# Mamba stage of a decoder kernel: delta's softplus ahead of a copy, delta's two products on VectorE, B and C split by TensorE and ScalarE, V padded by ScalarE

## The chip, the cores and the metric

One core of a Trainium2 chip runs the whole program. The metric is the device time of one execution in microseconds (us). Three executions of the kernel before took 3538.15, 3561.35 and 3563.61 us; the median is 3561.35 us.

## The reference, cut to what matters

The model has two decoder layers on 16 sequences of 256 tokens of width 256. Layer 0 is a Mamba block, then a cross attention that uses the logarithm of the softmax, then a mixture of experts. Layer 1 is an attention, a cross attention and another mixture of experts. Only the Mamba block and the cross attention of layer 0 are touched:

```python
xx = silu(conv(x @ in_w.T) + conv_b)                      # u, 512 channels
delta, B, C = split(einsum('bdl,kd->blk', xx, xproj_w))   # rank 16, 16 states, 16 states
delta = softplus(delta @ dt_w.T + dt_b)
h_t = exp(delta_t * A) * h_{t-1} + delta_t * B_t * u_t     # over 256 tokens, for 16 states
y = einsum('bdn,bn->bd', h, C) + u * D
y = y * silu(res); x = layernorm(x + y @ out_w.T)
p = log_softmax(where(mask == 0, -1e9, q k / 4)); x = layernorm(x + (p @ v) @ Wo.T + bo)
```

## The kernel before, in words

The touched code is `first_phase`. A sequence is a batch here. Channels lie on the 128 partitions in four groups, so a tile such as `u`, `delta` or `work` is 128 x (4 x 256). The 16 states of a batch are 16 **steps**. The five instruction streams (TensorE, VectorE, ScalarE, GpSimd, SyncE) are written out one after the other, and each walks the same slots: pass `it` from -1 to 18, and in each pass n from 0 to 15. In a slot each engine does the part of up to four batches: batch `it` is scanned (state n), batch `p = it+1` is prepared (projection, convolution, delta, B and C), batch `m = it-1` gets its output projection and the projections of the attention, batch `a_ = it-2` runs its attention, batch `e = it-3` ends. So 15 passes prepare a batch while another is scanned. The order on an engine is the order of the code in a slot; semaphores alone tie the engines together.

In every step: ScalarE takes `dA = exp(delta*A)` for the next step (L586, four instructions), GpSimd takes `delta*u*B` into `hs` two steps ahead (L712), VectorE scans (L487: `hs = dA*hs + hs` along the tokens) and multiplies by C (L498), TensorE had spread row C of that state over the partitions into bank `CB` (L330) and then adds the four groups of the last step into bank `Y` (L337). Beside it VectorE does two heads of the attention: a maximum each (L508, n below 8) or a product of scores and mask (L513, n from 8). TensorE gives the scores (L289, L290, L298) and multiplies the products by V (L314, after 4 heads); V lies padded with zeros in `Vpad`.

A batch p is prepared as follows. n = 8: `u` by Silu (L659). n = 9: TensorE L385 gives delta's low rank, B and C in bank G, ScalarE copies them to `dbc` (L667). n = 10: VectorE splits B and C into three bf16 parts in `bc3` by five small instructions (L566 to L573), because C is spread by a bf16 matmul. n = 10 and 11: TensorE L394, and ScalarE takes |x| into `delta` and relu(x) into `work` (L678, L679). n = 12: ScalarE copies bank G with `v_neg` of batch m (L641), which waits for TensorE L455, and after it takes Exp and Ln on delta (L683, L685): softplus(x) = relu(x) + ln(1 + exp(-|x|)). n = 13: GpSimd adds relu (L753); ScalarE waits for that, since `work` is then overwritten with u*D (L689, four instructions); GpSimd waits for that and takes u = delta*u (L757). GpSimd's `hs` for step 0 of batch p (in slot n = 14) needs this `u`, and ScalarE's `dA` for it (n = 15) needs `delta`.

GpSimd also pads V at n = 9 (L729, four strided copies) and takes the rests of q and k (L736, L742) and the output bias (L748). Bank G of PSUM serves in turn the projections of p and m, and each user waits until the one before has been read.

Of the kernel before, what the change touches and what calls it, by code (L numbers as in the profile page):

```python
# [8 lines left out]
BF16 = mybir.dt.bfloat16  # L9
# [69 lines left out]
def real(b):  # L79
    return 0 <= b < BATCH  # L80


def program(nc, a, out, scratch_q, scratch_o, scratch_s, scratch_v, scratch_b, scratch_x2, scratch_x2T, scratch_x3,
            scratch_x3T, scratch_x5, sorted_x, sorted_y):
    ctx = ExitStack()
    with ctx:
# [118 lines left out]
        def first_phase():  # L205
# [29 lines left out]
            bc_mid, bc_rest = sb("bc_mid", [32, T], BF16), sb("bc_rest", [32, T])  # L235
# [41 lines left out]
            def tensor_program():  # L277
# [47 lines left out]
                for it, n, g, p, m, a_, e in slots():  # L325

                    if in_scan(g + 1):
                        pe.wait_ge(S("bc"), 4 * ((g + 1) // NS) + 4)
# [52 lines left out]
                    if n == 9 and real(p):  # L381
# [5 lines left out]
                        G.free = S("low"), p + 1  # L387
# [61 lines left out]
                    if n == 12 and real(m):  # L449
# [8 lines left out]
                        G.free = S("v_neg"), m + 1  # L458
                    if n == 7 and real(m):
# [14 lines left out]
            def vector_program():  # L474
                dve.wait_ge(S("raw_dma"), 16)
                nc.vector.tensor_copy(consts[:, :], consts_raw).then_inc(S("consts"), 1)
                dve.wait_ge(S("const_dma"), 32)
                dve.wait_ge(S("mamba_dma"), 144)
# [3 lines left out]
                for it, n, g, p, m, a_, e in slots():  # L482
# [80 lines left out]
                    if n == 10 and real(p):  # L563
                        b3 = bc3[p % 2]
                        dve.wait_ge(S("low"), p + 1)
                        nc.vector.tensor_copy(b3[0:32, :], dbc[0:32, :]).then_inc(S("bc"), 1)  # L566
                        dve.wait_ge(S("bc"), 4 * p + 1)
                        nc.vector.tensor_tensor(bc_rest[:, :], dbc[0:32, :], b3[0:32, :], ALU.subtract).then_inc(S("bc"), 1)
                        dve.wait_ge(S("bc"), 4 * p + 2)
                        nc.vector.tensor_copy(bc_mid[:, :], bc_rest[:, :]).then_inc(S("bc_mid"), 1)  # L570
                        dve.wait_ge(S("bc_mid"), p + 1)
                        nc.vector.tensor_copy(b3[32:64, :], bc_mid[:, :]).then_inc(S("bc"), 1)
                        nc.vector.tensor_tensor(b3[64:96, :], bc_rest[:, :], bc_mid[:, :], ALU.subtract).then_inc(S("bc"), 1)  # L573

            def scalar_program():
# [3 lines left out]
                for it, n, g, p, m, a_, e in slots():  # L579
# [58 lines left out]
                    if n == 12 and real(m):  # L638
                        act.wait_ge(S("neg_v"), m + 1)
                        act.wait_ge(S("attT"), m - 1)  # L640
# [1950 lines left out]
```

## Time and profile before

| what | value |
| --- | --- |
| median of three executions | 3561.35 us (3538.15 to 3563.61) |
| the profiled execution's own time | 3541.97 us |
| its span, first to last instruction | 3540.7 us |
| granted TensorE clock, mean | 0.873 of full speed |
| busy share of the span: PE, PEld, DVE, ACT, POOL | 78%, 54%, 67%, 51%, 40% |

PE is TensorE's matmuls, PEld its weight loads, DVE is VectorE, ACT ScalarE, POOL GpSimd, SPq SyncE's queue. A busy PE is not a PE at its peak: its matmuls are pipelined. The touched phase is about the first 1,700 us of the span, and the scans lie between 63 and 1672 us.

### The profile page before, as it was taken

What the parts mean: (1) busy time and instruction counts of PE and PEld (TensorE: products, weight loads), DVE (VectorE), ACT (ScalarE), POOL (GpSimd) and SP (SyncE); (2) the same over time, 40 slices, a digit from 0 to 9 for tenths busy, and PEclk for the clock granted to TensorE, in tenths of its full rate; (3) what the DMA queues carried; (4) which work ended last, traced back from release to release, by engine and by line L of the source; (5) the groups of instructions that cost most, each with busy time, mean ns of one, the idle gap of its engine ahead of it and who ended that gap; (6) DMA issues with size and microseconds to landing.
All of it is one profiled execution on the core that took longest, in us unless ns stands there. A gap on an engine that the chain in (4) does not pass through costs nothing.

```text
span 3540.7 us, 51112 instructions
## 1 busy us (share of the span) xinstructions
PE 2758.9 (78%) x17814; PEld 1896.2 (54%) x17814; DVE 2388.1 (67%) x3928; ACT 1809.6 (51%) x4193; POOL 1414.2 (40%) x929
## 2 busy tenths in 40 slices
PE   4788898888888888887669935788888888738980
PEld 3345455544445554444348933566666666627980
DVE  3999999989989998998556553445545455523336
ACT  3566666656666665664436452244453444423435
POOL 2565555556555555655103552112122122241006
PEclk8888898989889898898779965899999999869995
DMA  2033331233332223332224344334344443334224
GB/s 76 30 66 63 66 67 44 57 63 66 69 66 64 45 60 63 66 66 51 39 85 129 121 147 134 80 84 101 89 102 99 95 107 73 89 119 129 78 69 139
DMA packets 303743, 288.35 MB, mean 81 GB/s; under 512 B 78244, under 2 KB 274996, under 8 KB 300420
## 3 DMA queue, kind: packets, MB, share of 16 engines
q1 hardware_dynamic: 290534, 249.68, 29.2%
q0 software_dynamic: 12960, 35.41, 3.4%
q8 instruction: 149, 2.44, 0.3%
q14 instruction: 100, 0.82, 0.1%
HBM read 197.70 MB, written 87.29 MB: 80 GB/s over the span
## 4 chain that ended last, share of the span: by engine, by line
PE 48%; DVE 27%; issue 6%; ACT 5%; DMA 3%; POOL 3%; SPq 1%; DVEq 0%; POOLq 0%; ACTq 0%
DVE hs L487 9%; PE bank L337 6%; PE bank L175 3%; PE bank L183 3%; DVE nmaxC L508 3%; DVE hs L498 2%; DVE topX L1866 2%; PE bank L1785 2%; PE bank L2241 2%; PE bank L2243 2%; PE bank L2242 2%; PE bank L1679 1%; DVE probsC L513 1%; PE bank L1660 1%; PE bank L377 1%
## 5 line engine op out<-in xcount | busy, mean ns | idle before, releaser
L712 POOL TENSOR_TENSOR hs<-u,b_all 128x1024 f32<-128x1024 f32 x256 | 607.0, 2371 | 543.9 <-DVE hs L487 339.9
L487 DVE TENSOR_TENSOR_SCAN hs<-dA,hs 128x1024 f32<-128x1024 f32 x256 | 678.1, 2649 | 65.0 <-ACT dA L586 43.8
L337 PE MATMUL bank<-hs,ident 128*128 128x512 f32 x1024 | 577.3, 693 | 2.0 <-DVE hs L498 2.0
L586 ACT ACTIVATE dA<-delta,w_A_log 128x255 f32<-128x255 f32 x1024 | 433.7, 506 | 81.0 <-DVE hs L487 80.7
L595 ACT ACTIVATE bank<-bank,nmaxC 128x256 f32<-128x256 f32 x512 | 228.3, 446 | 333.8 <-DVE nmaxC L508 333.8
L498 DVE TENSOR_TENSOR hs<-hs,bank 128x1024 f32<-128x1024 f32 x256 | 312.5, 1221 | 25.5 <-DVE hs L487 0.5
L337 PEld LDWEIGHTS bank<-hs,ident 128*128 128x128 f32 x1024 | 203.2, 220 | 168.9 <-issue 155.1
L330 PE MATMUL bank<-bc,consts 96*128 96x256 bf16 x256 | 77.1, 302 | 165.6 <-DVE hs L498 165.0
L508 DVE TENSOR_REDUCE nmaxC<-bank 128x2 f32<-128x512 f32 x256 | 165.2, 685 | 52.2 <-PE bank L290 52.1
L513 DVE TENSOR_TENSOR probsC<-bank,keepT 128x512 f32<-128x512 f32 x256 | 164.2, 683 | 31.3 <-PE bank L298 31.0
L1866 DVE TENSOR_REDUCE topX<-bank 128x3 f32<-128x384 f32 x256 | 130.0, 551 | 72.5 <-PE bank L1650 72.3
L2450 POOL DMA_INDIRECT w_raw<-sorted_y,y_index x64 | 63.3, 989 | 258.9 <-DMA sorted_y<-y_tile 239.7
L289 PE MATMUL bank<-k_packed,q_packed 96*128 96x256 bf16 x512 | 133.6, 292 | 17.9 <-DMA k_packed<-scratch_q 10.0
L330 PEld LDWEIGHTS bank<-bc,consts 96*128 96x128 bf16 x256 | 25.4, 100 | 223.1 <-DVE hs L498 136.8
L154 POOL TENSOR_TENSOR rstdG<-rstdG,root 128x2 f32<-128x2 f32 x16 | 11.1, 695 | 331.0 <-DVE rstdG L148 331.0
L1982 ACT ACTIVATE probsX<-bank 128x384 f32<-128x384 f32 x256 | 114.3, 505 | 50.2 <-PE bank L1663 50.2
L1660 PE MATMUL bank<-q_packed,k_packed 96*128 96x256 bf16 (+1 forms) x512 | 121.6, 250 | 21.7 <-ACT probsG L1988 17.6
L365 PE MATMUL bank<-xT_in,w_in_w 128*128 128x256 f32 x512 | 124.9, 388 | 15.2 <-DMA w_out_w<-in_out_wT 12.8
L290 PE MATMUL bank<-hide,consts 128*128 128x256 bf16 x512 | 133.2, 291 | 0.0
L1911 DVE TENSOR_TENSOR attG<-attG,sumG 128x512 f32<-128x512 f32 x16 | 11.1, 692 | 177.4 <-ACT sumG L1993 177.4
L298 PEld LDWEIGHTS bank<-q_packed,k_packed 96*128 96x128 bf16 x512 | 53.0, 109 | 140.3 <-issue 70.4
L2362 DVE COPY y_tile<-bank 128x256 f32<-128x256 f32 x71 | 30.1, 424 | 142.9 <-PE bank L2243 142.9
(463 smaller groups left out, 7625.1 us busy)
## 6 DMA issues: line engine op xcount, KB each, us to landing
b_all<-scratch_b SPq DMA_DIRECT2D x64, 512.0 KB, 3.8
sorted_y<-y_tile SPq DMA_DIRECT2D x141, 128.0 KB, 1.7
scratch_q<-q_parts SPq DMA_DIRECT2D x96, 128.0 KB, 2.0
q_packed<-scratch_q SPq DMA_DIRECT2D x96, 128.0 KB, 4.7
scratch_q<-k_parts SPq DMA_DIRECT2D x96, 128.0 KB, 7.2
k_packed<-scratch_q SPq DMA_DIRECT2D x96, 128.0 KB, 5.2
x_tile<-sorted_x SPq DMA_DIRECT2D x71, 128.0 KB, 2.0
ctxT<-in_ctxT SPq DMA_DIRECT2D x32, 256.0 KB, 6.4
```

The costliest lines, as they stand in the source:

```text
L289: nc.tensor.matmul(dst, q_packed[b % 2][:, h, q * P:(q + 1) * P], k_packed[b % 2][:, h, :], start=True, stop=False)
L290: i = nc.tensor.matmul(dst, identb, hide[b % 2][:, q, :], start=False, stop=True)
L337: i = nc.tensor.matmul(Y[half].t[:, :], ident[:, :], flat(hs[(g - 1) % 3][:, 2 * half:2 * half + 2, :]), start=state == 0, stop=state == N ...
L487: nc.vector.tensor_tensor_scan(flat(h[:, :, :]), flat(dA[g % 2][:, :, :]), flat(h[:, :, :]), 0.0, ALU.mult, ALU.add).then_inc(S("scanned"), 1)
L498: nc.vector.tensor_tensor(h[:, :, :], h[:, :, :], CB[g % 2].t[:, 0:T].unsqueeze(1).broadcast_to([P, DT, T]), ALU.mult).then_inc(S("multipl ...
L508: nc.vector.tensor_reduce(nmax[:, :, j], halves(HB[j % 2].t[:, :]), AX.X, ALU.max, negate=True).then_inc(S("nmax"), 1)
L513: nc.vector.tensor_tensor(probs[(16 * a_ + j) % 7][:, :, :], halves(HB[j % 2].t[:, :]), keepT[a_ % 2][:, :, :], ALU.mult).then_inc(S("prob ...
L586: i = nc.scalar.activation(dA[(g + 1) % 2][:, d, 1:], delta[b % 2][:, d, 1:], ACT.Exp, scale=A[:, d, (g + 1) % NS:(g + 1) % NS + 1])
L595: i = nc.scalar.activation(k.t[:, q * T:(q + 1) * T], k.t[:, q * T:(q + 1) * T], ACT.Exp, bias=nmax[:, q, h:h + 1], accum_out=sums[:, q, h ...
L712: nc.gpsimd.tensor_tensor(hs[(g + 2) % 3][:, :, :], u[b % 2][:, :, :], b_all[:, (g + 2) % 8, :].unsqueeze(1).broadcast_to([P, DT, T]), ALU ...
L1660: nc.tensor.matmul(k.t[:, at:at + n], k_packed[b % 2][:, h, c * P:(c + 1) * P], q_packed[b % 2][:, h, q0:T], start=True, stop=False)
L1866: nc.vector.tensor_reduce(top[s][:, :, at], k.t[:, 0:T + P].rearrange("p (k n) -> p k n", k=3), AX.X, ALU.max, negate=True).then_inc(S("to ...
```

## The change

- The four copies of V into `Vpad` (n = 9) go from GpSimd to ScalarE.
- VectorE's five instructions that split B and C go away. ScalarE copies the first bf16 part straight from bank G, right after `dbc`. In n = 13 and 14 TensorE computes what is left, identity times `dbc` minus the parts so far (one fp32 matmul and one bf16 matmul with a matrix `less` of minus ones on the diagonal), and ScalarE copies it as the next part. The last part is so written at n = 14, not at n = 10.
- relu(x) is written to `xx_pad`, which is free after the convolution, not to `work`. With that u*D no longer waits for delta and moves from n = 13 to n = 11, behind relu and ahead of n = 12.
- In n = 12 ScalarE takes Exp and Ln first and the copy `v_neg` after them.
- The addition of relu and the product delta*u go from GpSimd to VectorE, at the end of n = 13.
- More semaphores are handed on to the phases behind (`retire`), with no other work there.

```diff
-            bc_mid, bc_rest = sb("bc_mid", [32, T], BF16), sb("bc_rest", [32, T])
+            less = sb("less", [64, 32], BF16)
...
# TensorE
-                        pe.wait_ge(S("bc"), 4 * ((g + 1) // NS) + 4)
+                        pe.wait_ge(S("bc"), 3 * ((g + 1) // NS) + 3)
...
-                        G.free = S("low"), p + 1
+                        G.free = S("bc"), 3 * p + 1
...
+                    if n in (13, 14) and real(p):
+                        k = n - 13
+                        pe.wait_ge(S("less"), 2)
+                        pe.wait_ge(S("low"), p + 1)
+                        pe.wait_ge(S("bc"), 3 * p + k + 1)
+                        pe.wait_ge(*G.free)
+                        nc.tensor.matmul(G.t[0:32, 0:T], ident[0:32, 0:32], dbc[0:32, :], start=True, stop=False)
+                        nc.tensor.matmul(G.t[0:32, 0:T], less[0:32 * k + 32, :], bc3[p % 2][0:32 * k + 32, :],
+                                         start=False, stop=True).then_inc(S("bc_less"), 1)
+                        G.free = S("bc"), 3 * p + k + 2
# VectorE
-                    if n == 10 and real(p):
...
-                        nc.vector.tensor_tensor(b3[64:96, :], bc_rest[:, :], bc_mid[:, :], ALU.subtract).then_inc(S("bc"), 1)
+                    if n == 13 and real(p):
+                        dve.wait_ge(S("softplus"), 2 * p + 2)
+                        dve.wait_ge(S("relu"), 4 * p + 4)
+                        nc.vector.tensor_tensor(delta[p % 2][:, :, :], delta[p % 2][:, :, :], xx_pad[:, :, TAPS - 1:], ALU.add).then_inc(S("delta"), 1)
+                        dve.wait_ge(S("delta"), p + 1)
+                        dve.wait_ge(S("skip"), 4 * p + 4)
+                        dve.wait_ge(S("x_proj"), p + 1)
+                        nc.vector.tensor_tensor(u[p % 2][:, :, :], delta[p % 2][:, :, :], u[p % 2][:, :, :], ALU.mult).then_inc(S("du"), 1)
# ScalarE
+                        act.wait_ge(S("delta"), p)          # n = 2 and 3, ahead of xx_pad's copies
...
-                    if n == 12 and real(m):                  # v_neg: moved behind Exp and Ln of n = 12
...
                         nc.scalar.activation(dbc[:, :], G.t[0:2 * NS + RANK, 0:T], ACT.Copy).then_inc(S("low"), 1)
+                        act.wait_ge(S("spread_c"), NS * (p - 1))
+                        nc.scalar.activation(bc3[p % 2][0:32, :], G.t[0:32, 0:T], ACT.Copy).then_inc(S("bc"), 1)
+                    if n == 9 and real(m):
+                        act.wait_ge(S("v_added"), m + 1)
+                        act.wait_ge(S("valued"), 4 * (m - 1))
+                        for c in range(TT):
+                            for odd in range(2):
+                                nc.scalar.activation(Vpad..., V..., ACT.Copy).then_inc(S("v_padded"), 1)
...
-                            nc.scalar.activation(work[p % 2][:, d, :], x, ACT.Relu, bias=dt_b[:, d:d + 1]).then_inc(S("relu"), 1)
+                            act.wait_ge(S("conv"), 2 * p + 2)
+                            nc.scalar.activation(xx_pad[:, d, TAPS - 1:], x, ACT.Relu, bias=dt_b[:, d:d + 1]).then_inc(S("relu"), 1)
...
+                    if n in (13, 14) and real(p):
+                        k = n - 13
+                        act.wait_ge(S("bc_less"), 2 * p + k + 1)
+                        nc.scalar.activation(bc3[p % 2][32 + 32 * k:64 + 32 * k, :], G.t[0:32, 0:T], ACT.Copy).then_inc(S("bc"), 1)
-                    if n == 13 and real(p):
-                        act.wait_ge(S("delta"), p + 1)
+                    if n == 11 and real(p):
+                        act.wait_ge(S("u_silu"), p + 1)
                         for d in range(DT):
                             nc.scalar.activation(work[p % 2][:, d, :], u[p % 2][:, d, :], ACT.Copy, scale=skip_w[:, d:d + 1]).then_inc(S("skip"), 1)
# GpSimd: the copies into Vpad (n = 9) and both products (n = 13) are gone
```

## Rows read from the trace of the kernel before

**Rows 1.** Busy time by stretch: us, then busy us of each engine, clock, DMA.
```profile
63.00:1672.00 1609.00, 1348.91 (x5812) 785.59 (x5813) 1473.55 (x1450) 995.78 (x2540) 936.07 (x464) 0.89 0.28 59
820.00:828.00 8.00, 8.00 (x32) 3.66 (x33) 7.40 (x8) 3.78 (x9) 5.10 (x4) 0.57 0.99 116
828.00:846.00 18.00, 13.08 (x76) 6.61 (x74) 15.09 (x14) 13.43 (x26) 10.97 (x5) 0.96 0.82 164
846.00:853.00 7.00, 4.64 (x9) 1.78 (x9) 6.90 (x5) 2.64 (x7) 4.58 (x3) 0.61 0.00 0
```

**Rows 2.** A group of instructions by line, 336 to 1577 us: count, busy us, mean ns, idle before.
```profile
L498 DVE TENSOR_TENSOR hs<-hs,bank 128x1024 f32<-128x1024 f32 x193 | 235.6, 1221 | 19.2 <-DVE hs L487 0.5
```

**Rows 3.** Waits, 336 to 1577 us: total us, times, longest us.
```profile
ACT v_neg L641 <- PE bank L455: 43.1, 12, 5.6
...
DVE hs L487 <- ACT dA L586: 33.6, 12, 3.7
```

**Rows 4.** VectorE in order of time, steps 10 to 15 of one batch: start, us.
```profile
820.43 1.29 DVE L513 TENSOR_TENSOR probsC<-bank,keepT 128x512 f32<-128x512 f32 x2 [0.49 <-PE bank L298]
821.64 1.04 DVE L566 CAST bc<-dbc 32x256 bf16<-32x256 f32 x1
822.71 1.25 DVE L568 TENSOR_TENSOR bc_rest<-dbc,bc 32x256 f32<-32x256 f32 x1
...
825.97 2.29 DVE L487 TENSOR_TENSOR_SCAN hs<-dA,hs 128x1024 f32<-128x1024 f32 x1
...
838.94 1.28 DVE L513 TENSOR_TENSOR probsC<-bank,keepT 128x512 f32<-128x512 f32 x2
842.72 2.29 DVE L487 TENSOR_TENSOR_SCAN hs<-dA,hs 128x1024 f32<-128x1024 f32 x1 [2.50 <-ACT dA L586]
...
847.45 4.34 DVE L487 TENSOR_TENSOR_SCAN hs<-dA,hs 128x1024 f32<-128x1024 f32 x1
...
854.23 2.28 DVE L487 TENSOR_TENSOR_SCAN hs<-dA,hs 128x1024 f32<-128x1024 f32 x1
```

**Rows 5.** TensorE in order of time, same batch.
```profile
820.00 0.61 PE L298 MATMUL bank<-q_packed,k_packed 96*128 96x256 bf16 x4 [2.47 <-DVE lseTC L503]
...
827.73 0.60 PE L298 MATMUL bank<-q_packed,k_packed 96*128 96x256 bf16 x4
...
846.48 0.37 PE L330 MATMUL bank<-bc,consts 96*128 96x256 bf16 x1 [3.96 <-DVE hs L498]
```

**Rows 6.** ScalarE in order of time, same batch.
```profile
830.86 1.71 ACT L586 ACTIVATE dA<-delta,w_A_log 128x255 f32<-128x255 f32 x4
835.67 0.60 ACT L641 ACTIVATE v_neg<-bank 128x512 f32<-128x512 f32 x1 [3.10 <-PE bank L455]
...
838.52 1.15 ACT L685 ACTIVATE delta<-delta,one 128x1024 f32<-128x1024 f32 x1
...
842.59 1.69 ACT L689 ACTIVATE work<-u,w_D 128x256 f32<-128x256 f32 x4
```

**Rows 7.** GpSimd in order of time, same batch.
```profile
822.50 1.20 POOL L742 TENSOR_TENSOR k_parts<-k_proj,k_parts 128x512 bf16<-128x512 f32 x1
...
837.84 2.36 POOL L712 TENSOR_TENSOR hs<-u,b_all 128x1024 f32<-128x1024 f32 x1 [2.37 <-DVE hs L487]
...
847.30 2.34 POOL L712 TENSOR_TENSOR hs<-u,b_all 128x1024 f32<-128x1024 f32 x1
```

**Rows 8.** The start: ScalarE's Ln, GpSimd's product, VectorE's first scan.
```profile
53.12 1.15 ACT L685 ACTIVATE delta<-delta,one 128x1024 f32<-128x1024 f32 x1
...
58.56 2.34 POOL L757 TENSOR_TENSOR u<-delta,u 128x1024 f32<-128x1024 f32 x1 [1.87 <-issue]
...
63.48 4.34 DVE L487 TENSOR_TENSOR_SCAN hs<-dA,hs 128x1024 f32<-128x1024 f32 x1 [18.71 <-POOL hs L712]
```

**Rows 9.** A batch whose steps 12 and 13 TensorE ran slow: TensorE, VectorE.
```profile
723.02 3.62 PE L337 MATMUL bank<-hs,ident 128*128 128x512 f32 x4
...
738.68 2.29 DVE L487 TENSOR_TENSOR_SCAN hs<-dA,hs 128x1024 f32<-128x1024 f32 x1 [3.71 <-ACT dA L586]
```

More of the change, by code:

```diff
@@ L477, in vector_program @@
                 dve.wait_ge(S("const_dma"), 32)
+                for j in range(2):
+                    nc.vector.tensor_scalar(less[32 * j:32 * j + 32, :], ident[32 * j:32 * j + 32, 32 * j:32 * j + 32], -1.0, None,
+                                            ALU.mult).then_inc(S("less"), 1)
                 dve.wait_ge(S("mamba_dma"), 144)
@@ L637, in scalar_program @@
                         nc.scalar.activation(q_parts[:, 0, :, :], q_proj[:, :, :], ACT.Copy).then_inc(S("q_part"), 1)
-                    if n == 12 and real(m):
-                        act.wait_ge(S("neg_v"), m + 1)
-                        act.wait_ge(S("attT"), m - 1)
-                        nc.scalar.activation(v_neg[m % 2][:, :, :], halves(G.t[:, :]), ACT.Copy).then_inc(S("v_neg"), 1)
                     if n == 7 and real(m):
@@ L685, in scalar_program @@
                         nc.scalar.activation(d, d, ACT.Ln, bias=one[:, 0:1]).then_inc(S("softplus"), 1)
-                    if n == 13 and real(p):
-                        act.wait_ge(S("delta"), p + 1)
+                    if n == 12 and real(m):
+                        act.wait_ge(S("neg_v"), m + 1)
+                        act.wait_ge(S("attT"), m - 1)
+                        nc.scalar.activation(v_neg[m % 2][:, :, :], halves(G.t[:, :]), ACT.Copy).then_inc(S("v_neg"), 1)
+                    if n in (13, 14) and real(p):
[4 more added lines that the diff above has]
+                        act.wait_ge(S("u_silu"), p + 1)
                         for d in range(DT):
@@ L749, in gpsimd_program @@
                                                 ALU.add).then_inc(S("biased"), 1)
-                    if n == 13 and real(p):
-                        pool.wait_ge(S("softplus"), 2 * p + 2)
-                        pool.wait_ge(S("relu"), 4 * p + 4)
-                        nc.gpsimd.tensor_tensor(delta[p % 2][:, :, :], delta[p % 2][:, :, :], work[p % 2][:, :, :], ALU.add).then_inc(S("delta"), 1)
-                        pool.wait_ge(S("delta"), p + 1)
-                        pool.wait_ge(S("skip"), 4 * p + 4)
-                        pool.wait_ge(S("x_proj"), p + 1)
-                        nc.gpsimd.tensor_tensor(u[p % 2][:, :, :], delta[p % 2][:, :, :], u[p % 2][:, :, :], ALU.mult).then_inc(S("du"), 1)
             def sync_program():
@@ L841, in first_phase @@
                     e.wait_ge(S(f"x2_store{i}"), 8 * BATCH)
-            once = ("u_silu gate_silu x_proj low delta du gated out_proj bc_mid x_proj kept_sum neg_v v_neg cols attT "
+            once = ("u_silu gate_silu x_proj low delta du gated out_proj x_proj kept_sum neg_v v_neg cols attT "
                     "o_proj x1_turned x1T q_proj k_proj v_proj v_added")
             retire({name: BATCH for name in set(once.split())})
+            retire({"bc": 3 * BATCH, "bc_less": 2 * BATCH, "less": 2})
             retire({name: STEPS for name in ("spread_c", "multiplied", "summed", "decay", "scanned", "dbu",
                                              "scores1", "scores2", "nmax", "exp1", "probs")})
-            retire({name: 4 * BATCH for name in ("in_proj", "bc", "abs", "relu", "skip", "v_padded", "valued")})
+            retire({name: 4 * BATCH for name in ("in_proj", "abs", "relu", "skip", "v_padded", "valued")})
+            retire({name: BATCH for name in ("biased", "lse_turned", "lseT", "ln_sums", "v_cols", "x2_turned", "x2T", "rstd_a", "rstd_c")})
+            retire({name: 2 * BATCH for name in ("in_pad", "conv", "dt_proj", "res_in", "softplus", "y_taken", "values_lse", "nlse", "masked",
+                                                 "q_biased", "k_biased", "q_part", "k_part", "q_rest", "k_rest")})
+            retire({"ln_a": 8 * BATCH, "ln_c": 8 * BATCH, "conv_out": 4 * BATCH, "negated": 3 * BATCH})
         ROWS = BATCH * TT
```

22 lines of the change are left out of this document (4 added, 18 removed).

## The prediction
> **What bounds the kernel now.** I read the busy time by stretch first. From 63 to 1672 us, where the scans run, VectorE is busy 1474 of 1609 us, TensorE 1349, ScalarE 996, GpSimd 936 [rows 1]. So VectorE sets the pace, TensorE is close behind, and only this phase is touched. Next I followed VectorE through one batch in order of time, and beside it the other engines in the same 35 us. Three things stand out between step 10 and the next batch. First, VectorE goes from its score products (they end at 821.64) to the next scan only at 825.97: 4.33 us for the five small instructions that split B and C [rows 4]. Second, the scan of step 14 starts at 842.72, 2.50 us late, for ScalarE's dA [rows 4]; that dA is late because ScalarE stood 3.10 us for v_neg before it could take Exp and Ln [rows 6]. The waits say that it is so in every batch: 12 waits of 33.6 us for dA, 12 of 43.1 us for v_neg [rows 3]. Third, the scan of step 15 takes 4.34 us and not 2.29, because GpSimd's product for `hs` (847.30 to 849.64) runs then [rows 4, 7]: VectorE gets its turn when GpSimd ends, and 849.64 + 2.2 is the scan's end. That GpSimd product is so late because the one of delta*u stood ahead of it.
>
> **The change, part by part,** on this batch. Names of steps are n.
>
> (a) Split of B and C. VectorE is free at 821.64 for scan 11, 4.33 us sooner. But TensorE is late here: it stood 2.47 us for VectorE's lseT and then works without a break from 820.00, at a granted clock of 0.57, about its lower level of 1.2 GHz [rows 1, 5]. The scores for step 11 start at 827.73 and the first head's are there at about 828.0 [rows 5]. Scan 11 and its multiplication by C need 3.5 us and end at 825.2, so VectorE then waits 2.8 us for TensorE. Scan 12 so starts at 828.0 + 1.2 = 829.2, where it started at 825.97 + 4.73 = 830.7. Gain here **1.5 us**, and 2.8 us are given back to a wait that now hides under the split.
>
> (b) Moved u*D and V's copies, on ScalarE. u*D (four instructions, 1.69 us less overlap, 1.6 [rows 6]) now stands between relu (ends about 830.9) and dA of step 13 (830.86 to 832.5 [rows 6]): dA ends at 834.15. Scan 13 would start at 833.9, so it loses 0.25 us. V's four copies of 128 columns and the first copy of B and C stand in n = 9 ahead of dA for scan 11. No row shows such a copy; the nearest is u*D's, 0.4 us each for 256 columns, which gives 1.6 us as upper end, and half, 0.8, as lower. I take 1.3 plus 0.3. They end at about 817.8, dA at 819.5, and scan 11 wants it at 821.64: nothing, at either end. The first relu and Abs of n = 10 wait for TensorE until 824, so nothing moves there either. The Trainium skill ("ScalarE: Activation LUTs", What ACT_TABLE_LOAD costs) gives 186 ns + 0.833 ns per column for a copy, 93 ns of it overlapped: an estimate of 0.8 us for the four, which changes nothing in the sum.
>
> (c) softplus before v_neg. Exp, table load, Ln now run from 834.15 to 837.6 (3.45 us as between 836.2 and 839.67 [rows 6]); v_neg, waiting no more (TensorE's neg_v is done at 835.6), to 838.1; table load and dA of step 14 another 3.0 to **841.1**, where it was 842.7.
>
> (d) The two products on VectorE. Each reads two f32 tensors of 1024 columns from SBUF. The nearest row is L498, 1.22 us with one operand in PSUM [rows 2]; upper end the scan's 2.29, lower end 1.1. I take 1.2, so 2.4 us more on VectorE per batch. Score products of step 13 end 834.15 + 4.7 = 838.8, Ln is done by then, but GpSimd's product for step 15 starts when scan 13 ends, 836.4, and holds to 838.8 [rows 7]; at most 0.1 us of waiting. delta ends at 840.0, u at 841.1, just when dA is there. So scan 14 starts at 841.1 instead of 842.72: from 829.2 on that is 0.1 us more than before ((842.72 - 830.7) is 12.0, now 11.9 with the 0.25). What stood as a wait is now work.
> Behind the waiting delta product stand scan 14 and everything of VectorE.
> That two-operand products take turns with GpSimd is what the trace shows: bc_rest, 256 columns, took 1.25 us beside GpSimd's 822.50 to 823.70 [rows 4, 7]. The Trainium skill ("GPSIMD Engine Reference", Specifications) says the same of VectorE instructions with two SBUF inputs. By it the work moved to VectorE can stand behind a GpSimd instruction each time; rival 2 prices this.
>
> (e) GpSimd's product for step 0 then starts when scan 14 ends, 843.4, and ends at 845.8, when scan 15 starts. So scan 15 takes 2.3 to 2.4 us: **2.0 us** gained. Scan 0 starts at 850.4 instead of 854.23.
>
> (f) B and C's second and third part. TensorE's pass of n = 13 waits for v_neg (838.1), then two short matmuls, under 1 us; the copy follows dA at 841.4; the second pass follows the values of n = 14, about 842.5; the copy follows dA of step 15, about 843.4. TensorE's spread for step 0 waits for multiplied 14 anyway (844.5). Nothing, with 1.1 us to spare; the cover is that TensorE idles 3.96 us before 846.48 now [rows 5].
>
> Sum: 854.23 - 850.4 = **3.8 us** per ordinary batch. Three passes of the twelve in the waits are slow ones: TensorE at half clock in steps 11 to 13 as well (3.62 us for four sums), and a wait of 3.7 us [rows 3, 9] (9 x 2.5 + 3 x 3.7 = 33.6). There TensorE holds steps 11 and 12 where they were, and (a) gives nothing; (c) and (d) give 0.5, (e) 2.0: **2.5 us**. Before the first scan nothing overlaps. Now Ln ends 54.3, GpSimd's u at 60.9, the first scan at 67.8 [rows 8]. After: u*D ahead of Exp costs 1.6, both products take 2.4, so u is ready at 58.3: **2.6 us**. 15 passes prepare a batch under scans: 12 x 3.8 + 3 x 2.5 + 2.6 = 55.7. That is 3542 - 56 = 3486 us by the profiled execution, and 3561 - 56 = 3505 by the median, which lies 0.5% above it. I forecast 3496, between the two, with a range of its own of 3475 to 3520.
>
> **Rivals.**
> 1. *TensorE keeps its clock.* The idle times ahead of the slow stretches shrink (3.96 us before 846.48 to under 2), and the slow passes may not come back. If steps 10 and 11 ran at the full level too, the 2.8 us given back in (a) stay: 15 x 2.8 = 42, and 3 x (3.8 - 2.5) = 4 from the slow passes. Time 3496 - 46 = **3450**. Against it: the 2.47 us of idle time that comes ahead of 820.00 is untouched.
> 2. *The two engines take turns at the wrong places.* GpSimd's rest of k now starts at 816.1, as scan 10 does; if it goes first, scan 10, lseT and TensorE's stretch are 1.15 us late. And if each product on VectorE waits for a whole GpSimd instruction of 2.36 once more, 15 x (1.15 + 2.36) = 53 of the 56 us are gone: **3525 to 3549**. For it: order between them is decided by tenths of a us.
> 3. *Slower: TensorE drops to its lower clock for all of steps 10 to 15 and becomes the bound.* It has more to do (four short matmuls) and its idle times move. From 820 to 853 it is busy 25.7 us [rows 1]; the middle 13.1 us are at 0.96. At half clock they take 26, in all 39 us against a window of 33 now. 12 x 6 = 72 more than now: **3630**. It decides as soon as TensorE's work in this window is over 33 us. Against it: three passes in twelve have a slow stretch and it is not that long.
> 4. *It does nothing,* since all of it hides behind TensorE, as in (a): about 3550, within rival 2's chance. But in the ordinary batch TensorE idles 3.96 us ahead of step 15 [rows 5], so (e) can't be.
>
> **Numbers.** Forecast 0.52, rival 1 0.15, rival 2 with the smaller versions of the gain 0.25, rival 3 0.08. Beyond 1% (36 us, which is about what can be told from no change here) faster lies under 3526: nearly all of the first two and a tenth of rival 2, 0.67; within 1% 0.25; slower 0.08. The range takes in rivals 1 and 2 and leaves out rival 3: 3445 to 3555 (the last 6 us for the median's own distance from the profiled execution).
>
> **What would show it.** VectorE's scan 11 starts right after the score products, and a wait of 2 to 3 us for the scores of step 11 follows. No wait of ScalarE for L455. delta and u on VectorE 1.2 us each. Scan 15 takes 2.3 to 2.4 us. From the score products of step 10 to scan 0 in an ordinary batch 854.23 - 820.43 = 33.8 us become 30.0. Wrong it would be if the slow TensorE stretches move into steps where it is the bound, or if VectorE waits at n = 13 for Ln.

## The result, and where the time went

The changed kernel took a median of 3541.23 us (20 runs) against 3556.35 us (20 runs): ratio 0.9944, 95% interval 0.9933 to 0.9956, so about 20 us, or 15 us by the medians. A second set gave 0.9921 (0.9895 to 0.9948). It is faster, but by less than 1%: the forecast was 3496 us and 56 us of gain, with 3445 to 3555 as range, and 3475 to 3520 for the forecast's own case without the rivals. The sign and the wide range held, the narrow range did not, and the forecast gain was two to nearly four times the measured 15 to 28 us.

The page of the profile after (first its span, then its part 1: busy us, share, instructions):

```profile
span 3532.7 us, 51274 instructions
...
PE 2791.4 (79%) x17910; PEld 1907.8 (54%) x17910; DVE 2376.7 (67%) x3882; ACT 1838.3 (52%) x4305; POOL 1332.7 (38%) x833
```

GpSimd's busy time falls from 40% to 38%, ScalarE's rises by 29 us, VectorE's falls by 11 us. The two profiled spans differ by 8 us only, but not because the scan phase moved little. A pass is the time from one batch's first scan to the next one's, and the phases, read by the starts of the scans, are:

| us | before | before again (e1) | after | after again (e5) |
| --- | --- | --- | --- | --- |
| first scan | 63.5 | 63.1 | 63.4 | 60.2 |
| passes 0 and 1 | 175.1 | 174.8 | 164.0 | 166.6 |
| mean of passes 2 to 14 | 102.95 | 102.94 | 101.47 | 101.76 |
| scans of pass 15 begin | 1576.9 | 1576.1 | 1546.5 | 1549.6 |
| behind the last V product of the first phase | 1768 | 1784 | 1788 | 1782 |

By the first pair of profiles the scans of pass 15 begin 30 us sooner, by the second pair 26 us. The code behind the first phase is the same but for the semaphores handed on, and took 1768 us in the first profile of before and 1774 to 1791 us in the 17 others of this study: the profile from which the forecast was worked out had a good later part, 16 us shorter than in e1. So the changed kernel's 30 us showed as 8 in the first pair of profiles, and as 20 to 28 in the ratios.

**An ordinary pass came out nearly as forecast.** VectorE of the changed kernel, steps 10 to 15 of pass 3, in order of time (start, us):

```profile
392.67 1.29 DVE L526 TENSOR_TENSOR probsC<-bank,keepT 128x512 f32<-128x512 f32 x2 [0.49 <-PE bank L298]
393.87 3.20 DVE L500 TENSOR_TENSOR_SCAN hs<-dA,hs 128x1024 f32<-128x1024 f32 x1
...
400.33 1.29 DVE L526 TENSOR_TENSOR probsC<-bank,keepT 128x512 f32<-128x512 f32 x2 [1.93 <-PE bank L298]
401.54 3.12 DVE L500 TENSOR_TENSOR_SCAN hs<-dA,hs 128x1024 f32<-128x1024 f32 x1
...
411.82 1.22 DVE L579 TENSOR_TENSOR delta<-delta,xx_pad 128x1024 f32<-128x1024 f32 x1
413.07 1.22 DVE L583 TENSOR_TENSOR u<-delta,u 128x1024 f32<-128x1024 f32 x1
414.21 2.28 DVE L500 TENSOR_TENSOR_SCAN hs<-dA,hs 128x1024 f32<-128x1024 f32 x1
...
418.93 2.28 DVE L500 TENSOR_TENSOR_SCAN hs<-dA,hs 128x1024 f32<-128x1024 f32 x1
...
423.65 2.68 DVE L500 TENSOR_TENSOR_SCAN hs<-dA,hs 128x1024 f32<-128x1024 f32 x1
```

These answer to [rows 4]. Scan 11 follows the score products at once (393.87), a wait of 1.93 us for the scores of step 11 comes behind it, the two products take 1.22 us each, scan 14 (414.21) has no wait, and scan 15 (418.93) takes 2.28 us where it took 4.34. From the scan of step 10 to scan 0 it is 35.4 us (423.65 - 388.26), where it was 38.2 (854.23 - 816.03). That is 2.8 us for the forecast 3.8. Most of the rest is in the second scan row, scan 12: 3.12 us for 2.28, since GpSimd's product for step 13 (400.15 to 402.50) had waited for TensorE's late sums of step 10 and stood in front of it.

**In more than half of the passes it did not.** TensorE's granted clock is at its lower level for longer there, through steps 11 and 12, and TensorE is then the bound. Busy time by stretch of pass 5 (columns as in [rows 1]), then TensorE, VectorE and ScalarE in order of time:

```profile
592.00:601.00 9.00, 7.14 (x28) 3.33 (x29) 7.22 (x7) 4.10 (x11) 7.75 (x4) 0.61 0.83 123
601.00:619.00 18.00, 18.00 (x65) 8.36 (x64) 13.60 (x11) 13.80 (x28) 7.07 (x3) 0.72 0.80 144
...
601.00:611.00 10.00, 10.00 (x31) 4.17 (x33) 6.91 (x7) 6.53 (x17) 4.30 (x2) 0.50 0.94 214
```

```profile
593.86 0.91 PE L298 MATMUL bank<-q_packed,k_packed 96*128 96x256 bf16 x4 [2.46 <-DVE lseTC L516]
...
602.83 1.29 DVE L526 TENSOR_TENSOR probsC<-bank,keepT 128x512 f32<-128x512 f32 x2 [2.83 <-PE bank L298]
...
605.34 3.62 PE L337 MATMUL bank<-hs,ident 128*128 128x512 f32 x4
...
609.43 1.29 DVE L526 TENSOR_TENSOR probsC<-bank,keepT 128x512 f32<-128x512 f32 x2 [1.16 <-PE bank L298]
...
614.04 0.60 ACT L707 ACTIVATE v_neg<-bank 128x512 f32<-128x512 f32 x1 [0.64 <-PE bank L455]
...
616.10 1.29 DVE L526 TENSOR_TENSOR probsC<-bank,keepT 128x512 f32<-128x512 f32 x2 [1.21 <-PE bank L298]
...
620.53 2.29 DVE L500 TENSOR_TENSOR_SCAN hs<-dA,hs 128x1024 f32<-128x1024 f32 x1
```

TensorE is busy all 18 us from 601 to 619 at a mean granted clock of 0.72 (0.50, its lower level, up to 611), where an ordinary pass of before had 0.96 from 828 to 846 [rows 1], and VectorE waits for it in three steps running. TensorE's work piles up behind the low stretch, so the delay is longest at scan 13 to 14: 9.90 us for 7.12, and the pass takes 105.4 us. A pass in which that step takes over 8.9 us is called slow here: 3 of 13 before (passes 6, 9, 12), 7 of 13 after (5, 8, 10 to 14), and 7 again in the second profile of after (3, 6, 8, 9, 10, 12, 13).

From scan 10 to scan 14 an ordinary pass took 26.5 us before and takes 25.7 after (means). Slow passes stand 3.1 us above that before (29.6) and 3.6 us above it after (29.3; 4.3 in the second profile). The low stretch that begins in steps 10 and 11 lasts some 7 us in an ordinary pass of either kernel, or less, and in a slow pass 14 us before and 10 to 17 us after. A second place also got worse: scan 3 to 4 takes 8.8 to 9.1 us for 7.4 in 3 passes before and in 6 after, in both profiles.

**The start gained what was forecast, but the first pair of profiles hides it.** The first scan came at 63.48 us before [rows 8] and at 63.36 after, yet everything ahead of it was later in that execution: ScalarE's last relu started at 48.95 before and at 51.19 after. Before (start, us):

```profile
48.95 0.48 ACT L679 ACTIVATE work<-bank,w_dt_b 128x256 f32<-128x256 f32 x1
```

and after the change (ScalarE, VectorE, GpSimd):

```profile
51.19 0.48 ACT L697 ACTIVATE xx_pad<-bank,w_dt_b 128x256 f32<-128x256 f32 x1
...
59.95 0.37 ACT L712 ACTIVATE bc<-bank 32x256 bf16<-32x256 f32 x1 [1.47 <-PE bank L466]
60.33 1.28 ACT L596 ACT_TABLE_LOAD   x1
...
59.37 1.22 DVE L583 TENSOR_TENSOR u<-delta,u 128x1024 f32<-128x1024 f32 x1
63.36 4.17 DVE L500 TENSOR_TENSOR_SCAN hs<-dA,hs 128x1024 f32<-128x1024 f32 x1 [2.77 <-ACT dA L596]
...
60.74 4.65 POOL L739 TENSOR_TENSOR hs<-u,b_all 128x1024 f32<-128x1024 f32 x2 [38.73 <-issue]
```

and the same in the second profile of after (e5):

```profile
47.98 0.48 ACT L697 ACTIVATE xx_pad<-bank,w_dt_b 128x256 f32<-128x256 f32 x1
...
60.16 4.18 DVE L500 TENSOR_TENSOR_SCAN hs<-dA,hs 128x1024 f32<-128x1024 f32 x1 [2.77 <-ACT dA L596]
```

From the last relu to the first scan it is 12.2 us in both profiles of after and 14.5 in both of before: 2.3 us gained, for the 2.6 forecast. The two copies of B's and C's parts do wait for TensorE ahead of the table load and the first dA, and the scan waits for that dA. But GpSimd's product for step 0, half of the 4.65 us from 60.74, ends at about 63.1 anyway. In e4, which has the rest of the change at this place and no such copies, the distance is 12.0 us. So the copies cost 0.2 us. Where the last relu itself falls differs by 5 us between the 18 profiles (46.7 to 51.7).

### The profile page after: what moved, and what is told of

It reads as the page before. It is cut to its first block, busy times and chain, and to the rows that moved or that the text cites. A ratio compares the mean times of both kernels' runs of the same rounds, so it can differ in the third digit from the quotient of the medians.

```text
span 3532.7 us, 51274 instructions
## 1 busy us (share of the span) xinstructions
PE 2791.4 (79%) x17910; PEld 1907.8 (54%) x17910; DVE 2376.7 (67%) x3882; ACT 1838.3 (52%) x4305; POOL 1332.7 (38%) x833
## 3 DMA queue, kind: packets, MB, share of 16 engines
q8 instruction: 150, 2.46, 0.3%
## 4 chain that ended last, share of the span: by engine, by line
PE 49%; DVE 31%; issue 7%; ACT 4%; DMA 4%; POOL 3%; SPq 1%; DVEq 0%; POOLq 0%; ACTq 0%
DVE hs L500 11%; PE bank L337 5%; PE bank L183 3%; PE bank L175 3%; DVE nmaxC L521 3%; DVE probsC L526 2%; DVE hs L511 2%; DVE topX L1882 2%; PE bank L1801 2%; PE bank L2257 2%; PE bank L365 2%; PE bank L2259 2%; PE bank L2258 2%; PE bank L377 2%; PE bank L1695 1%
## 5 line engine op out<-in xcount | busy, mean ns | idle before, releaser
L337 PE MATMUL bank<-hs,ident 128*128 128x512 f32 x1024 | 567.4, 682 | 2.0 <-DVE hs L511 2.0
L337 PEld LDWEIGHTS bank<-hs,ident 128*128 128x128 f32 x1024 | 201.8, 219 | 167.8 <-issue 154.1
L526 DVE TENSOR_TENSOR probsC<-bank,keepT 128x512 f32<-128x512 f32 x256 | 164.5, 684 | 63.5 <-PE bank L298 62.9
L2466 POOL DMA_INDIRECT w_raw<-sorted_y,y_index x64 | 63.4, 990 | 259.9 <-DMA sorted_y<-y_tile 240.7
L365 PE MATMUL bank<-xT_in,w_in_w 128*128 128x256 f32 x512 | 125.0, 388 | 16.9 <-DMA w_out_w<-in_out_wT 14.5
L2057 ACT ACTIVATE q_parts<-q_proj 128x512 bf16<-128x512 f32 x32 | 20.1, 630 | 214.7 <-DVE q_proj L1954 194.2
```

What stands on the lines that cost most here:

```text
L337: i = nc.tensor.matmul(Y[half].t[:, :], ident[:, :], flat(hs[(g - 1) % 3][:, 2 * half:2 * half + 2, :]), start=state == 0, stop=state == N ...
L365: i = nc.tensor.matmul(ACC.t[:, half * T:(half + 1) * T], in_w[:, c, n0:n0 + P], xT_in[:, c, :], start=c == 0, stop=c == FT - 1)
L526: nc.vector.tensor_tensor(probs[(16 * a_ + j) % 7][:, :, :], halves(HB[j % 2].t[:, :]), keepT[a_ % 2][:, :, :], ALU.mult).then_inc(S("prob ...
```

## The experiments

Theory: TensorE's lower clock at steps 10 to 12, which follows its idle time before the scores of step 10, takes back what the change frees. Rivals: the change's own edits cost it (split of B and C on TensorE, products on VectorE, semaphores), or the clock has nothing to do with it. "Ratio" is always to the kernel before, and "pass" the mean of passes 2 to 14; the first phase ends with TensorE's last V product.

| run | ratio, 95% interval | pass, us | first phase ends, us |
| --- | --- | --- | --- |
| e1 before again | 1.0009, 0.9989 to 1.0029 | 102.94 | 1772 |
| e2 softplus first | 1.0031, 1.0015 to 1.0047 | 103.83 | 1789 |
| e3 split of B and C | 1.0005, 0.9990 to 1.0021 | 102.48 | 1769 |
| e4 products on VectorE | 0.9979, 0.9954 to 1.0003 | 102.93 | 1770 |
| e14 V's copies | 0.9992, 0.9978 to 1.0006 | 102.71 | 1770 |
| e5 after again | 0.9921, 0.9895 to 0.9948 | 101.76 | 1747 |
| e15 after, semaphores as before | 0.9937, 0.9916 to 0.9958 | 101.73 | 1748 |
| e6 after + early lseT | 0.9799, 0.9772 to 0.9826 | 98.68 | 1705 |
| e7 after + matmuls at step 10 | 0.9798, 0.9774 to 0.9822 | 98.60 | 1702 |
| e8 after + matmuls at 10 and 14 | 0.9797, 0.9771 to 0.9823 | 98.40 | 1704 |
| e16 e6 + x1 sooner | 0.9796, 0.9771 to 0.9820 | 97.78 | 1695 |
| e13 before + early lseT | 1.0095, 1.0074 to 1.0117 | 105.56 | 1807 |
| e9 before + matmuls at step 10 | 1.0100, 1.0076 to 1.0124 | 105.54 | 1805 |
| e10 e2 + matmuls | 1.0104, 1.0079 to 1.0129 | 105.29 | 1807 |
| e11 e3 + matmuls | 0.9901, 0.9876 to 0.9925 | 100.23 | 1733 |
| e12 e4 + matmuls | 0.9994, 0.9978 to 1.0009 | 103.28 | 1773 |

**Before again (e1).** No edit.

> The kernel before, unchanged, profiled once more. Theory: in the profile of before the scans of pass 15 begin at 1576.9 us and the last V product of the first phase (L314) at 1773.7 us, in that of after 1546.5 and 1745.9; yet the span is only 8 us shorter, so unchanged code behind 1774 us took 20 us longer. If this is TensorE's clock falling differently from one execution to the next, this profile too will differ from the first by 10 to 20 us behind 1774 us, and by under 5 us before it. Rival (the later loss comes from what the change did to the semaphores): here the later part takes the same 1767 us within 3 us.

As expected. The first phase came out the same to under 1 us, with the slow passes at the same places (6, 9, 12); the part behind took 1784 us for 1768. So differences of 15 us behind the first phase are no effect of a change.

**One part at a time, on the kernel before (e2, e3, e4, e14).**

> Before with one edit: v_neg is copied after Exp and Ln in n = 12. Theory: the 2.5 us wait of scan 14 for dA goes and nothing else, 2.5 us in 12 of 15 passes and up to 3.7 in the others: about -30 us (0.991). Rival (TensorE is the bound there anyway, as its slow stretches spread): under -10 us.

```diff
# e2, ScalarE, n = 12
-  v_neg copy; Exp; Ln
+  Exp; Ln; v_neg copy
```

A miss in sign. The 2.5 us went and more came back one step later. GpSimd, ScalarE, VectorE of e2 in order of time:

```profile
846.27 4.41 POOL L754 TENSOR_TENSOR delta<-delta,work 128x1024 f32<-128x1024 f32 x1
...
850.71 1.70 ACT L690 ACTIVATE work<-u,w_D 128x256 f32<-128x256 f32 x4 [5.19 <-POOL delta L754]
...
854.04 3.00 DVE L487 TENSOR_TENSOR_SCAN hs<-dA,hs 128x1024 f32<-128x1024 f32 x1 [2.98 <-ACT dA L586]
```

GpSimd's delta is issued when scan 14 (846.25) is, waits for it and takes 4.41 us for 2.35; ScalarE stands 5.19 us for it before u*D, and dA of step 15 stands behind u*D. Scan 14 to 15 takes 7.8 us for 4.7. By these rows softplus sooner is worth something only with the products off GpSimd and u*D out of that chain.

> Before with one edit: B and C split by TensorE and ScalarE instead of VectorE's five instructions. Theory: 4.3 us go from VectorE between steps 10 and 11, TensorE's slow stretch gives 2.8 of them back at the scores of step 11, so 1.5 us per pass, -15 to -25 us in all (0.994 to 0.996). Rival (a later TensorE bound): slow stretches at steps 11 to 13 come in more than half the passes, each 4 to 5 us longer, and the time is that of before or over it (1.000 to 1.005).

```diff
# e3: as in the change: TensorE's residues at n = 13, 14, ScalarE's three copies
-  VectorE, n = 10: five instructions
```

The rival's value, 1.0005, though with fewer slow passes than it wanted. Scan 10 to 11 took 5.6 us, 4 us less, as in the change, and scan 11 to 12 then 6.9 to 8.5 us for 4.7 in 11 of 13 passes. Five of 13 passes had a scan 13 to 14 of 9.6 to 10.3 us, where before has three.

> Before with one edit group: relu into xx_pad, u*D at n = 11, both products on VectorE. Theory: the two products fill VectorE's wait for dA at step 14 (2.5 us), and scan 15 no more stands behind GpSimd: 2.0 us a pass, -25 to -30 us in all (0.992). Rival (2.4 us more on VectorE, in full): no change, 1.000 to 1.002.

```diff
# e4: relu into xx_pad, u*D at n = 11, products
-  GpSimd, n = 13: delta + relu; delta * u
+  VectorE, n = 13: delta + relu; delta * u
```

0.9979, between theory and rival, with an interval that takes in no change. Its passes say why: two of the early ones took 99.9 and 99.7 us, as the theory has it, and passes 10 to 14 took 105.8 us each, with the same slow steps in each (6.35 us from scan 12 to 13, 10.41 from 13 to 14).

> Before with V's four copies on ScalarE alone. Theory: 3.4 us less on GpSimd, 0.8 to 1.6 us more on ScalarE, neither on the path; GpSimd's rest of k comes 3 us sooner and no more holds up the split of B and C (1.25 us for 0.4): 0 to -1.5 us per pass, 0.994 to 1.000, unless a shift of the slow stretch takes it back. Rival (dA is late behind the copies): over 1.003.

```diff
-  nc.gpsimd.tensor_copy(Vpad..., V...)
+  nc.scalar.activation(Vpad..., V..., ACT.Copy)
```

As expected: scan 10 to 11 took 9.25 us for 9.71, and the whole 0.9992, which can't be told from no change. In the changed kernel a copy takes 292 ns:

```profile
L682 ACT ACTIVATE Vpad<-V 128x128 f32<-128x128 f32 x48 | 10.7, 292 | 0.0
```

Four of them take 0.9 us together (590.69 to 591.58 in pass 5): 1.3 was too much. The Trainium skill ("ScalarE: Activation LUTs", What ACT_TABLE_LOAD costs), from which the estimate of 0.8 us came, agrees with the trace: 186 + 0.833 x 128 is an estimate of 293 ns for one copy, and 292 were measured.

**The clock, in the changed kernel (e5 to e8).**

> The changed kernel itself, profiled once more. Theory: the first phase repeats (scans of pass 15 begin at 1546 +- 2 us, last V product at 1745) and the part behind it takes 1784 to 1790 us again, as it did in the second profile of before (1784) and in those of the three single edits (1785 to 1789); the 1768 of the first profile of before was the odd one. Rival (the part behind is slower by the change): nothing decides here, but a part behind of about 1768 would refute it at once.

The part behind took 1782 us, so the 1768 was the odd one. The first phase was 3 us off what was expected: scans of pass 15 at 1549.6, last V product at 1747.

> The changed kernel, and VectorE copies lseT at the end of slot 9 and not after scan 10. TensorE then need not stand 2.5 us before the score products of step 10. Theory (what the change freed was given back through TensorE's lower clock at steps 10 to 13, which follows this idle time): the stretch at steps 10 to 12 runs at the upper level, scan 11 to 12 falls from 7.7 to about 4.7 us, scan 13 to 14 stays at 7.1 without the 9 to 10 of the slow passes; 3 to 5 us per pass, -45 to -65 us against the changed kernel, about 0.98 against before. Rival (the clock falls by the lower load of the steps as a whole): the slow stretch moves by a step and the time changes by under 10 us.

```diff
-                    if n == 10 and real(a_):          # VectorE, behind scan 10
+                    if n == 9 and real(a_):           # VectorE, at the end of slot 9
                         dve.wait_ge(S("lse_turned"), a_ + 1)
                         nc.vector.tensor_copy(lseT[:, :], HB[0].t[0:H, 0:T])
```

> The changed kernel, and TensorE runs 16 bf16 matmuls of 256 columns, of no use, in its idle time before the score products of step 10 (they write a bank that is overwritten by the values). Nothing else is moved. Theory: TensorE doesn't drop its clock after it, 2.8 us come back at the scores of step 11 in ordinary passes and the slow passes go: -35 to -60 us against the changed kernel. Rival (the low clock has nothing to do with this idle time): up to 1.7 us more per pass, +0 to +25 us.

```diff
# TensorE, before the scores of step 10
+                        pe.wait_ge(*ACC.free)
+                        for _ in range(16):
+                            nc.tensor.matmul(ACC.t[:, 0:T], identb, consts[:, 0:T], start=True, stop=True)
```

Both gave 0.980: 38 and 42 us less than the changed kernel measured beside them (3533 to 3495 and 3491). That is within the theory's range for e7 and short of its 45 to 65 us for e6. e7 is the cleaner of the two, for it moves nothing and only adds work. Its TensorE in order of time:

```profile
882.05 1.91 PE L345 MATMUL bank<-consts 128*128 128x256 bf16 x16
884.68 0.61 PE L298 MATMUL bank<-q_packed,k_packed 96*128 96x256 bf16 x4 [0.72 <-DVE lseTC L520]
...
887.40 1.88 PE L337 MATMUL bank<-hs,ident 128*128 128x512 f32 x4
889.12 0.60 PE L298 MATMUL bank<-q_packed,k_packed 96*128 96x256 bf16 x4
```

The idle time before the scores is 0.72 us for 2.47 [rows 5], the four sums (L337) take 1.88 us, where they took 3.16 in pass 3 and 3.62 in pass 5 of the changed kernel, and the scores of step 11 are there 4.4 us after those of step 10, where it was 7.7 [rows 5]. Scan 11 to 12 takes 5.64 us for 7.7, no pass of 13 is slow at step 13, and passes 3 to 14 take 98.7 to 99.3 us. What VectorE waits for, 336 to 1500 us (total us, times, longest), in the changed kernel and in e7:

```profile
DVE probsC L526 <- PE bank L298: 41.7, 44, 2.9
```

```profile
DVE probsC L530 <- PE bank L298: 12.2, 24, 0.5
```

and the mean granted clock of the same stretch (the last three columns: clock, DMA share, GB/s), in the changed kernel and in e7:

```profile
336.00:1500.00 1164.00, 1023.85 (x4612) 608.27 (x4612) 1069.52 (x1096) 776.51 (x2047) 624.05 (x275) 0.91 0.29 62
```

```profile
336.00:1500.00 1164.00, 1023.17 (x4929) 620.51 (x4927) 1086.95 (x1119) 801.70 (x2092) 644.83 (x283) 0.96 0.31 65
```

> As the one before, with 20 more such matmuls at the end of slot 14, where TensorE idles 2.8 us before step 15. Theory: the low stretch at steps 15 and 0 (four sums in 3.62 us) goes too; scan 0 (2.4 to 2.7 us) and scan 1 (3.5) lose what they stand behind GpSimd, whose products wait for these sums: 0.5 to 1.5 us per pass more than the one before. Rival: same time as the one before.

```diff
# as e7, and at the end of slot 14
+                        pe.wait_ge(*G.free)
+                        for _ in range(20):
+                            nc.tensor.matmul(G.t[:, 0:T], identb, consts[:, 0:T], start=True, stop=True)
```

The rival's value: 0.9797. The low stretch at steps 15 and 0 only got shorter, from some 7 us to 3.4 in most passes, and the time didn't follow: nothing here shows those steps bound by TensorE's clock.

Not all was gain in e6, e7 and e8. Summed over passes 2 to 14, e7 took 25 us less than the changed kernel at scan 11 to 12, 5 at 12 to 13 and 17 at 13 to 14, and 11 us more at scan 3 to 4, which now takes 9.07 us in 12 of 13 passes (6 in the changed kernel). One slow stretch went and another came in nearly every pass.

**The same two edits in the kernel before (e9, e13).**

> The kernel before with the same 16 useless matmuls at step 10. It measures what holding TensorE's clock is worth without the change. Theory: in before the clock matters only in 3 of 13 passes (step 14, 3 us each) and in 4 (step 4, 1.7 us), as VectorE's split of B and C hides the slow stretch: 0.996 to 1.002. Then the change is worth 0.9798 against this kernel, about 60 us. Rival (the useless matmuls help either kernel alike): 0.98 to 0.985.

> The kernel before with the early copy of lseT alone (the changed kernel gains about 39 us by it, 0.980 against 0.992 of before). Theory: in before VectorE's split of B and C stands between steps 10 and 11, so TensorE idles there whatever lseT does, its slow stretch only moves to another step, and softplus then waits for v_neg: 1.000 to 1.010, as with the useless matmuls in before (1.010). Rival (the early copy is worth its 35 to 40 us in any kernel): 0.989.

The matmuls cost 36 us in before (1.0100, above either expectation of e9), and so does the early lseT (1.0095, as expected for e13, whose text rests on e9). The waits of e9, 336 to 1500 us:

```profile
ACT v_neg L645 <- PE bank L459: 89.9, 11, 8.6
...
DVE hs L491 <- ACT dA L590: 40.8, 11, 3.7
```

These answer to [rows 3]. ScalarE waits 8.2 us per pass for neg_v, where it was 3.6. Now the chain v_neg, Exp, Ln, dA of step 14 is at its worst in every pass: scan 13 to 14 takes 9.6 to 10.2 us for 7.3, and scan 3 to 4 takes 9.07 in most. TensorE of e9 behind scan 11 of pass 7, in order of time, and the stretch from scan 11 to scan 13:

```profile
840.68 0.39 PE L330 MATMUL bank<-bc,consts 96*128 96x256 bf16 x1 [3.33 <-DVE hs L502]
840.87 3.62 PE L337 MATMUL bank<-hs,ident 128*128 128x512 f32 x4
```

```profile
837.01:846.47 9.46, 6.13 (x28) 2.34 (x26) 9.25 (x9) 3.37 (x9) 4.25 (x2) 0.64 0.91 218
```

VectorE's split of B and C stands between scans 10 and 11 and leaves TensorE without work there, 3.33 us long. TensorE runs at its upper level from scan 10 to 11 (1.00), and the low stretch, which came ahead of scan 11, now comes behind it (0.64), just ahead of neg_v. The mean clock from 336 to 1577 us even rose, 0.92 for 0.90 in before: what counts is where the low stretch falls.

So each kernel has idle times of its own behind which its clock falls, and the same edit, the early lseT, is worth -38 us in one and +37 in the other. With the early lseT in both, the change is worth 0.9799 / 1.0095 = 0.971 (both intervals together about 0.967 to 0.974), some 100 us.

**Parts with the useless matmuls (e10, e11, e12).**

> Before, softplus ahead of v_neg alone (that was 1.0031), with the useless matmuls of step 10. Theory: scan 14 comes 2.5 us sooner, but GpSimd's two products are then on the path: the scan of step 15 is 3 us later than before's (7.8 for 4.7 us), as in the run without the matmuls; -5 to +5 us against before. Rival (the clock took this edit's gain): -25 us or more.

> Before, split of B and C alone (1.0005), with the useless matmuls. Theory: TensorE was what gave its 4.3 us back; now 2.5 to 3.5 us per pass stay, -35 to -50 us, 0.987 to 0.990. Rival (VectorE waits for ScalarE at step 14 that much longer): -10 to -20 us.

> Before, relu to xx_pad, u*D at n = 11 and the products on VectorE alone (0.998), with the useless matmuls. Theory: passes of 99.9 us in all of the scan phase (those that run without slow steps did so in the run before), 2.0 us per pass less than before, -30 us, 0.991. Rival: as without them, 0.998.

The edits are e2, e3 and e4, each with e7's. The split, which was worth nothing alone (1.0005), gives 0.9901, 37 us as expected, with passes of 99.5 to 101.5 us from pass 3 on and no slow step 13. Against e9 (1.0100) it is 2% faster. It is the part that makes the gain possible; that it does so because TensorE has work again at step 11 is read from the rows and was not tested apart. For e10 and e12 the expectation failed. With VectorE's split still there, scan 13 to 14 takes 8.9 to 10.2 us in all 13 passes of e12, as in e9; in e10 it takes 5.4 to 6.3 us for the 4.7 of most passes of e2, and scan 3 to 4 takes 8.9 to 9.1 in 11 of 13.

**What was left (e15, e16).**

> The changed kernel without the added handing on of semaphores. Theory: it costs and gives nothing, 0.992 to 0.995 as the changed kernel. Rival (fewer semaphores make the waits of the later phases slower): the part behind the first phase is over 5 us shorter than 1782.

```diff
-            retire({name: BATCH for name in ("biased", ...)})   # and the two lines behind it
```

0.9937 and 1791 us behind the first phase: as expected, the semaphores show no effect. Six of 13 passes are slow in this third profile of the changed scan code.

> The changed kernel with the early lseT and with VectorE's sum x1 taken ahead of the two maxima of step 2, so that TensorE gets bank G for the output projection of the attention 1.2 us sooner (it idled 2.66 us there and ran at half clock behind it: step 3 to 4 9.07 for 7.39 us). Theory: 1 to 2.5 us per pass less than with the early lseT alone, 0.973 to 0.978. Rival (the maxima come later and hold up TensorE and ScalarE alike): 0.980 or over.

```diff
# VectorE, n = 2
-  two maxima (L508); x1 = bank G + x_in
+  x1 = bank G + x_in; two maxima
```

TensorE's output projection at step 2, with the idle time ahead of it, in e6 and then in e16:

```profile
834.31 3.48 PE L183 MATMUL bank<-w_x0o,attTC 128*128 128x256 f32 x8 [2.66 <-DVE x L539]
```

```profile
832.40 1.99 PE L183 MATMUL bank<-w_x0o,attTC 128*128 128x256 f32 x8 [1.46 <-DVE x L519]
```

With 1.46 us of idle time it runs at the upper level, and scan 3 to 4 takes 7.36 us for 9.07, in every pass. But a slow stretch shows up at scan 6 to 7, 6.4 us for 5.5, in 8 of 13 passes: 0.9 us per pass are left of 1.7, and the ratio (0.9796) can't be told from e6's. Both expectations were missed narrowly. Its median is 3488 us, against 3556 for before beside it, and it can't be told from e6, e7 and e8.

## Why the prediction was wrong

- **The step that failed** is the sum's "12 x 3.8 + 3 x 2.5". It took the number of slow passes from before, three, and gave each a gain of its own, 1.3 us less than an ordinary one's. The slow passes became 7 of 13, and a pass that turns slow loses far more than 1.3 us: some 3.6 us from scan 10 to scan 14 alone. For passes 2 to 14 the sum says 10 x 3.8 + 3 x 2.5 = 45.5 us; measured were 19 (15 in the second pair). From scan 10 to 14 the forecast had a gain of 17 us there, and they took 5 us more than before. An ordinary pass gained 0.8 us in this stretch, 10 us in all. Slow passes cost 7 x 3.6 = 25 us, where before's three cost 9, so their number took back 16 us. Scan 3 to 4, for which the sum has no term, took back another 4.5. e7, which only adds work in TensorE's idle time, has no pass slow at step 13, and is 42 us faster than the changed kernel. Some 22 us of its gain lie between scans 12 and 14, mostly the slow passes; the 25 us at scan 11 to 12 are for the larger part what (a) had foreseen as given back to the scores.
- The working had the rows for it in hand. It read that TensorE works without a break from 820.00 to 828 at 0.57, and that VectorE would now arrive earlier. With that slack gone, a low stretch that lasts longer is paid in full, while in before VectorE's own 4.3 us covered its first part. The covering is read from the rows of e3, whose scan 11 to 12 takes 6.9 to 8.5 us in 11 of 13 passes as soon as the 4.3 us are gone.
- **(a) the split** held, with its wait in the right place: 1.5 us were foreseen of 4.3, with 2.8 given back to TensorE's scores. Measured in an ordinary pass: scan 11 at once and 3.20 us long (behind a GpSimd instruction), a wait of 1.93 us, scan 10 to 12 13.3 us (5.61 + 7.66) for 14.7 (9.94 + 4.73), so 1.4 us.
- **(b), (c), (f)** held: no wait for v_neg in ordinary passes, dA of step 14 in time, the spread of C never late. At the start 2.6 us were foreseen and 2.3 gained. The prediction calls 67.8 the first scan; by [rows 8] it starts at 63.48, and 67.8 is its end, which changes nothing in the sum.
- **(d)** held for the size, 1.22 us each, and not for the wait of "at most 0.1 us". In 9 of 12 passes delta's sum stood behind GpSimd and took 1.6 to 2.1 us; the mean of the twelve is 1.78.
- **(e)** held: 4.34 us to 2.28. The parts of an ordinary batch, 1.5 + 0.1 + 2.0, add up to 3.6 and not 3.8: the sum puts scans 14 and 15 behind each other in 4.7 + 4.6 us, and they take 4.72 each.
- A term was missing: GpSimd's product for step 13 waits for TensorE's late sums and stands in front of scan 12 (3.12 us for 2.28). Scan 12 to 13 so takes 5.4 to 6.6 us for 4.72 in every pass from 2 on, and 5.5 in e7 too.
- Passes 0 and 1, which have no attention, gained 5.0 and 6.1 us (4.7 and 3.5 in the second pair), for 3.8 each.
- **Rival 1** described e7 and not the changed kernel: with TensorE's clock held at steps 10 to 13 the time is 3491 us, where the rival's sum was 3450. Its ground for doubt, that the idle time ahead of 820.00 is untouched, was right: that idle time is 2.46 us in all 13 passes of both kernels, and the low clock stayed. **Rival 3** was near the mechanism and far too large: the low clock spread through steps 11 and 12 and made TensorE the bound there, in half of the passes and not in all. **Rival 2** showed by a whole instruction in e2 alone (4.41 us for 2.35); in the changed kernel delta's sum and scan 12 lost 0.4 to 0.9 us each to GpSimd.
- That the measured time lies inside the wide range is in part luck: the range was drawn to take in rival 2's prices, and the gain was lost to another cause.
- The forecast stood between profile and median; the profile of before was itself 16 us short behind the first phase (e1).

What stays open: why the low stretch lasts through step 12 in one pass and ends with step 11 in the next, with the same work ahead of it. The passes of one kernel settle to a common length when it recurs in each (105.8 us in e4, e9 and e13), or alternate (e11: 99.5 and 101.5, by scan 3 to 4), and no run here sets where it ends. Nor do the rows give a length of idle time at which the clock falls. The 2.46 us before step 10 was followed by the lower level in every pass of before and of after, and 1.46 us before step 2 in none (e16). The 2.66 us before step 2 was followed by it in all twelve passes of e6, and in the changed kernel in six of nine.

## What to carry to other kernels

When the engine you relieve waits for TensorE next, ask what clock TensorE has there, and count the slow stretches as a cost that the change can multiply; here an idle time of 2.5 us ahead of a busy stretch was the place. Test it with a few useless matmuls in that idle time: if the time falls, reorder something small so that TensorE need not wait, here a copy of 0.4 us taken ahead of a scan of 2.3. Try such an edit on top of the change and not only on the kernel before: there it cost as much as it gave here. And before reading a gain off two profiles, line both up at the same event: here the start and the part behind the scans each moved by more than what was looked for.

## What the runs showed of the hardware

- Useless work made the changed kernel faster, and the kernel before slower by 36 us: 16 matmuls per pass, about 1.9 us of TensorE, took 3 us off each pass of it (101.5 and 101.8 to 98.6).
- The same code behind the first phase took 1768 to 1791 us from one profile to another, whatever had been changed ahead of it, and 1768 and 1784 in the two of the kernel before, while that kernel's first phase repeats to under 1 us (3 us in the changed kernel).
- Passes settled to the same 105.8 us in three kernels with different work in them (e4, e9, e13), with the time spread differently over the steps. Why is open.
- A higher mean clock was not a shorter time: e9 had 0.92 over its scans for 0.90 in before, and took 36 us more.
- Where GpSimd and VectorE both want two operands from SBUF, either may be the one that waits: delta's sum on GpSimd took 4.41 us for 2.35 beside a scan (e2), a scan 4.34 for 2.29 beside GpSimd [rows 4].
